# Smaller pieces in a first attention, and another order at two later places, in a four-block attention kernel

**Profile.** The page is one execution under the profiler, slowest core; times in us unless marked ns, Lnnn a source line. Parts: engine busy times, 40 slices in busy tenths (PEclk is TensorE's granted clock), DMA queues, the critical chain, the costliest instruction groups (busy, mean ns, idle before and its releaser), DMA issues.

```text
span 1173.2 us, 24063 instructions
## 1 busy us (share of the span) xinstructions
PE 1062.5 (91%) x8248; PEld 936.7 (80%) x8248; DVE 727.7 (62%) x1747; ACT 715.2 (61%) x2080; POOL 317.5 (27%) x440
## 2 busy tenths in 40 slices
PE   7998897789978999999998989999999989778788
PEld 5776675677758979999998868999998979667588
DVE  7777574667886645555555645555555585667773
ACT  2776765677884456666655546666665452689852
POOL 5232543756540012211111103111112112143311
PEclk9999899899999999999999999999999999899899
DMA  5211011011101021111001101011111110100100
GB/s 171 66 46 41 22 43 33 15 23 27 45 20 53 19 90 46 46 46 46 19 29 68 46 1 57 35 46 46 46 46 37 37 54 1 48 18 19 48 10 28
DMA packets 29853, 48.09 MB, mean 41 GB/s; under 512 B 6627, under 2 KB 20389, under 8 KB 29734
## 3 DMA queue, kind: packets, MB, share of 16 engines
q1 hardware_dynamic: 29638, 46.49, 12.7%
q10 hardware_dynamic: 96, 0.07, 0.0%
HBM read 36.54 MB, written 1.05 MB: 32 GB/s over the span
## 4 chain that ended last, share of the span: by engine, by line
PE 66%; DVE 12%; ACT 10%; issue 7%; POOL 2%; SPq 1%; DMA 1%; ACTq 0%; DVEq 0%; POOLq 0%
PE ps L764 14%; PE ps L765 14%; PE ps L766 14%; PE ps L1008 4%; PE ps L984 4%; PE ps L1146 3%; ACT pt L1270 2%; PE ps L993 2%; PE ps L909 2%; DVE nm L1806 2%; PE ps L1133 1%; PE ps L1124 1%; PE ps L932 1%; DVE nmax L1609 1%; POOL pt L1857 1%
## 5 line engine op out<-in xcount | busy, mean ns | idle before, releaser
L1857 POOL TENSOR_TENSOR pt<-pt,prec 128x256 f32<-128x256 f32 (+1 forms) x224 | 180.8, 808 | 628.2 <-DVE prec L1678 500.4
L1325 ACT ACTIVATE pt<-ps,nmax 128x129 f32<-128x129 f32 x256 | 92.1, 366 | 101.0 <-DVE nmax L1670 100.2
L764 PE MATMUL ps<-rs 128*128 128x256 f32 x480 | 142.8, 298 | 4.1 <-DVE rs L1692 2.8
L1471 DVE TENSOR_TENSOR rs<-wraw,rs 128x256 fp32r<-128x256 f32 (+2 forms) x116 | 68.8, 595 | 124.5 <-ACT rs L1201 124.1
L765 PE MATMUL ps<-rs 128*128 128x256 f32 x480 | 135.9, 283 | 0.0
L766 PE MATMUL ps<-rs 128*128 128x256 f32 x480 | 135.8, 283 | 0.0
L1270 ACT ACTIVATE pt<-ps,nmax 128x256 f32<-128x256 f32 (+1 forms) x256 | 105.1, 423 | 42.6 <-DVE nmax L1609 42.3
L764 PE MATMUL ps<-ht,rs 128*128 128x256 f32 (+1 forms) x304 | 107.6, 354 | 9.0 <-DVE ht L1521 3.0
L766 PE MATMUL ps<-ht,rs 128*128 128x256 f32 (+1 forms) x304 | 101.4, 333 | 0.0
L765 PE MATMUL ps<-ht,rs 128*128 128x256 f32 (+1 forms) x304 | 101.3, 333 | 0.0
L764 PEld LDWEIGHTS ps<-rs 128*128 128x128 f32 x480 | 91.8, 191 | 7.9 <-DVE rs L1692 4.8
(11 more groups left out here) (206 smaller groups left out, 2998.8 us busy)
## 6 DMA issues: line engine op xcount, KB each, us to landing
wraw<-in_packs SPq DMA_DIRECT2D x52, 512.0 KB, 3.8
rs<-rs SPq DMA_DIRECT2D x222, 32.0 KB, 1.9
bvr<-in_l2rows SPq DMA_DIRECT2D x16, 256.0 KB, 4.6
rs<-rs SPq DMA_DIRECT2D x96, 16.0 KB
row<-in_rows SPq DMA_DIRECT2D x2, 640.0 KB, 4.9
XH<-in_packs SPq DMA_DIRECT2D x2, 512.0 KB, 4.0
out<-X SPq DMA_DIRECT2D x4, 256.0 KB, 2.1
X<-in_x SPq DMA_DIRECT2D x3, 256.0 KB, 3.3
```

Source lines behind the costliest of these rows:

```text
L764: nc.tensor.matmul(dst, w[0], m[1], start=start, stop=False)
L1325: last = nc.scalar.activation(prob[:, g % PROBS, k * D:k * D + P + 1], ps[:, S_BANK + g % 2, k * D:k * D + P + 1], ACT.Exp, bias=nmax[:, g ...
L1471: last = nc.vector.tensor_tensor(dst[1], src, f32(dst[0]), ALU.subtract)
L1857: nc.gpsimd.tensor_tensor(pr, pr, prec[:, u % 4, 0:nh].unsqueeze(2).broadcast_to([P, nh, keys]), ALU.mult)\
```

**Starting point.**

| | before |
|---|---|
| median of three runs | 1173.12 us |
| the profiled execution's own time | 1175.04 us |
| its span | 1173.2 us |
| mean granted TensorE clock | 0.978 |
| TensorE matmul busy | 1062.5 us, 91% |
| weight load busy | 936.7 us, 80% |
| VectorE busy | 727.7 us, 62% |
| ScalarE busy | 715.2 us, 61% |
| GpSimd busy | 317.5 us, 27% |
| chain that ended last | PE 66%, DVE 12%, ACT 10%, issue 7% |

**Reference program.**

```python
def _masked_instance_norm(x, mask):              # L0
    m = mask.astype(x.dtype)
    x = x * m
    n_valid = jnp.sum(m, axis=-1, keepdims=True)
    mean = jnp.sum(x, axis=-1, keepdims=True) / n_valid
    var = jnp.sum(x * x, axis=-1, keepdims=True) / n_valid - mean * mean
    x = (x - mean) / jnp.sqrt(jax.nn.relu(var) + EPS)
    return x * m
...
mean = jnp.einsum('bhqk,bhkd->bhqd', attn, v)
ex2 = jnp.einsum('bhqk,bhkd->bhqd', attn, v * v)
std = jnp.sqrt(jax.nn.relu(ex2 - mean * mean))
out = (_masked_instance_norm(x, mask) * std + mean) * mask.astype(x.dtype)
...
attn = jax.nn.softmax(scores, axis=-1)           # L1 and L3
attn_out = jnp.einsum('bhqk,bhkd->bhqd', attn, v)
hidden = attn_out @ out_w + out_b + residual
```

**Change tried.** In L0, the statistics of rows 1 to 7 are put at other ticks, and the six small operations that turn sums into variances, which stood directly behind the eighth statistics, become six events at ticks 74 to 79. Each result step of two rows becomes two steps of one row, two ticks apart. In L1, the transposes' copy (T) of a unit is put in front of the output sums (OUT) where both fall into one unit. In L3, the first key stack is put in front of the first query stack, and the transposed copy of the second pair of normalised rows goes from before the first scores to behind the second scores. One entry leaves a table of fill matmuls.

```diff
...
 L1_START = 140
 
 COVER = {("R", 54): 7, ("R", 125): 10, ("R", 126): 4, ("R", 127): 11}
-SEAM_COVER = {("nT", "L2nm", 0): 5, ("nT", "L2nm", 2): 6, ("pq", "L3", 0): 6, ("S", "L3", 2): 9}
+SEAM_COVER = {("nT", "L2nm", 0): 5, ("nT", "L2nm", 2): 6, ("S", "L3", 2): 9}
 
 LATE = {"L1": ("dq", "dk", "w", "nT"),
         "L3": ("dq", "dk", "pq", "pk", "OUT", "WO", "dv", "w", "nT")}
...
         put(16 * b + (1 if b else 4), "dv", b)
         put(16 * b + (4 if b else 5), "vq", b)
         if b:
-            put(10 * b, "xs", b)
+            put((10, 26, 30, 42, 46, 58, 62)[b - 1], "xs", b)
         put(87 + b if b < 4 else 72 + 8 * b, "xn", b)
         put(16 * b + 30, "OUT", b)
         put(16 * b + 32, "vr", b)
+    for k in range(6):
+        put(74 + k, "xf", k)
     put(3, "m2", 0)
     put(84, "sq", 0)
     put(86, "rs", 0)
...
     put(52, "w", "L1att1")
     put(119, "w", "L1sel0")
     put(121, "w", "L1sel1")
-    for k, (dev, mul, res, lat) in enumerate([(84, 91, 95, 119), (None, 93, 99, 123), (150, 152, 155, 160), (None, 154, 158, 164)]):
+    for k, (dev, mul, res, lat) in enumerate([(84, 91, 95, 119), (None, 93, 99, 123), (150, 152, 155, 160), (None, 154, 159, 164)]):
         if dev:
             put(dev, "dev", k // 2)
         put(mul, "mul", k)
-        put(res, "res", k)
+        for half in range(2):
+            put(res + 2 * half, "res", k, half)
         put(lat, "nT", "lat", k)
     put(131, "zk", 0)
     put(138, "zk", 1)
...
         put(total + 5 + k, "w", f"{ph}w2_1", 2 * k, 2)
     put(total + 4, "up", 0, 2)
     if ph == "L3":
+        put(1, "nT", "L3n1", 1)
         put(6, "nT", "L3n1", 2)
         put(10, "nT", "L3n1", 3)
         yield ("dk", 0, 0)
...
     else:
         for _, e, k in dense:
             yield (e, 0, k)
-    for _, e, k in prep:
+    for _, e, k in prep if ph == "L1" else prep[::-1]:
         yield (e, 0, k)
-    if ph == "L3":
-        yield ("nT", "L3n1", 1)
     for u in range(total + T_LAG + 4):
         s, r = divmod(u, per_step)
         if u < total:
...
             yield ("T", u - T_LAG)
         if w >= 0 and w < total and w % U == U - 1:
             yield ("PV", w // U)
-            if w % per_it == per_it - 1:
+            if ph == "L3" and w % per_it == per_it - 1:
                 yield ("OUT", w // per_it)
         if ph == "L1" and 0 <= u - T_LAG < total:
             yield ("T", u - T_LAG)
+        if ph == "L1" and 0 <= w < total and w % per_it == per_it - 1:
+            yield ("OUT", w // per_it)
 
         for it in range(c["iters"]):
             if w == (it + 1) * per_it + ((WO_LATE if ph == "L3" else 1) if it + 1 < c["iters"] else 0):
...
             def prep(ph, e, s, gi, a):
 
                 it, m = divmod(s, STEPS)
-                if s == 0 and e == "pq":
+                if s == 0 and e == ("pq" if ph == "L1" else "pk"):
                     pe.wait_ge(a["mask"], 1)
                     if ph == "L1":
                         taken(pe, "L1sel0")
...
                         for i in range(2):
                             last = nc.tensor.matmul(bank[:, gi * D:(gi + 1) * D], sel[:, 4 * (g % 4) + i, :], dq[i][:, g // 4, :],
                                                     start=i == 0, stop=i == 1)
-                    j_full(last, (a["stA"], nA * s + 1))
+                    j_full(last, (a["stA"], nA * s + (2 if (ph, s) == ("L3", 0) else 1)))
                     return
                 g = 2 * m
                 dst = bank[:, 0:2 * ATT[ph]["keys"]]
...
 
                 last = nc.tensor.matmul(dst.rearrange("p (m n) -> p m n", m=2)[:, :, 0:P], indr[:, :], mb13[:, 2 * it * P:(2 * it + 2) * P],
                                         start=False, stop=True, skip_group_check=True)
-                j_full(last, (a["stA"], nA * s + 2 + gi), (a["stD"], nD * s + 1 + gi))
+                j_full(last, (a["stA"], nA * s + (1 if (ph, s) == ("L3", 0) else 2)), (a["stD"], nD * s + 1))
 
             def att(ph, e, i, *k):
 
...
 
             def x_stats(b):
 
-                if b < B:
-                    if b == 0:
-                        link(nc.vector.tensor_reduce(sd[:, 2, :], mt8[:, :, :], AX.X, ALU.add))
-                    if b == 0:
-                        dve.wait_ge(x0_in, 32)
-                    else:
-                        dve.wait_ge(x_in[b // 2], 32)
-                    link(nc.vector.tensor_tensor_reduce(ms[:, 0, b, :], X[:, b, :], mt8[:, b, :], 1.0, 0.0, ALU.mult, ALU.add,
-                                                        sd[:, 3, b:b + 1]))
-                    last = nc.vector.tensor_tensor_reduce(ms[:, 1, b, :], ms[:, 0, b, :], ms[:, 0, b, :], 1.0, 0.0, ALU.mult, ALU.add,
-                                                          sd[:, 4, b:b + 1])
-                    if b == B - 1:
-                        link(last)
-                    else:
-                        last.then_inc(l0stat, 1)
-                    return
-                link(nc.vector.reciprocal(sd[:, 2, :], sd[:, 2, :]))
-                link(nc.vector.tensor_tensor(mv[:, :, 0], sd[:, 3, :], sd[:, 2, :], ALU.mult))
-                link(nc.vector.tensor_tensor(sd[:, 4, :], sd[:, 4, :], sd[:, 2, :], ALU.mult))
-                link(nc.vector.tensor_tensor(sd[:, 5, :], mv[:, :, 0], mv[:, :, 0], ALU.mult))
-                link(nc.vector.tensor_tensor(sd[:, 4, :], sd[:, 4, :], sd[:, 5, :], ALU.subtract))
-                nc.vector.tensor_scalar(sd[:, 0, :], sd[:, 4, :], 0.0, None, ALU.max).then_inc(l0stat, 2)
+                if b == 0:
+                    link(nc.vector.tensor_reduce(sd[:, 2, :], mt8[:, :, :], AX.X, ALU.add))
+                    dve.wait_ge(x0_in, 32)
+                else:
+                    dve.wait_ge(x_in[b // 2], 32)
+                link(nc.vector.tensor_tensor_reduce(ms[:, 0, b, :], X[:, b, :], mt8[:, b, :], 1.0, 0.0, ALU.mult, ALU.add,
+                                                    sd[:, 3, b:b + 1]))
+                last = nc.vector.tensor_tensor_reduce(ms[:, 1, b, :], ms[:, 0, b, :], ms[:, 0, b, :], 1.0, 0.0, ALU.mult, ALU.add,
+                                                      sd[:, 4, b:b + 1])
+                if b == B - 1:
+                    link(last)
+                else:
+                    last.then_inc(l0stat, 1)
+
+            def x_factors(k):
+
+                if k == 0:
+                    link(nc.vector.reciprocal(sd[:, 2, :], sd[:, 2, :]))
+                elif k == 1:
+                    link(nc.vector.tensor_tensor(mv[:, :, 0], sd[:, 3, :], sd[:, 2, :], ALU.mult))
+                elif k == 2:
+                    link(nc.vector.tensor_tensor(sd[:, 4, :], sd[:, 4, :], sd[:, 2, :], ALU.mult))
+                elif k == 3:
+                    link(nc.vector.tensor_tensor(sd[:, 5, :], mv[:, :, 0], mv[:, :, 0], ALU.mult))
+                elif k == 4:
+                    link(nc.vector.tensor_tensor(sd[:, 4, :], sd[:, 4, :], sd[:, 5, :], ALU.subtract))
+                else:
+                    nc.vector.tensor_scalar(sd[:, 0, :], sd[:, 4, :], 0.0, None, ALU.max).then_inc(l0stat, 2)
 
             def att(ph, e, i, *k):
 
...
                     x_stats(i)
                     if i == 0:
                         key_mask(slice(D, B * D))
-                    if i == B - 1:
-                        x_stats(B)
+                elif e == "xf":
+                    x_factors(i)
                 elif e == "m2":
                     second_mask()
                 elif e == "rs":
                     dve.wait_ge(l0sq, 1)
                     nc.vector.reciprocal(sd[:, 3, :], sd[:, 1, :]).then_inc(l0n, 1)
                 elif e == "res":
-                    two = slice(2 * i, 2 * i + 2)
+                    b = 2 * i + k[0]
                     dve.wait_ge(l0mul, i + 1)
-                    link(nc.vector.tensor_tensor(X[:, two, :], X[:, two, :], ms[:, 0, two, :], ALU.add))
-                    nc.vector.tensor_tensor(X[:, two, :], X[:, two, :], mt8[:, two, :], ALU.mult).then_inc(fin, 2)
+                    link(nc.vector.tensor_tensor(X[:, b, :], X[:, b, :], ms[:, 0, b, :], ALU.add))
+                    nc.vector.tensor_tensor(X[:, b, :], X[:, b, :], mt8[:, b, :], ALU.mult).then_inc(fin, 1)
                 elif e == "dq" and i == 0:
                     bank = j_take()
                     dve.wait_ge(Z["xq"], 1)
```

**Estimate beforehand.** The prediction took a chain of short steps alternating between TensorE and VectorE as the bound, so TensorE's idle holes count. About 2 + 2.5 + 1.5 = 6 us less gave 1167.3 us, range 1163.0 to 1171.3.

**Effect.** New time over old: 0.9961, so close to no change.

| | before | after |
|---|---|---|
| median | 1173.18 us (4 runs, 1172.62 to 1173.58) | 1167.95 us (4 runs, 1166.30 to 1168.75) |
| ratio to before | | 0.9961, 95% interval 0.9948 to 0.9973 |
| the profiled execution's own time | 1175.04 us | 1168.75 us |
| its span | 1173.2 us | 1167.0 us |
| mean granted clock of the span | 0.978 | 0.979 |

A forecast was written before the change was run, and what follows sets the result against it.

The forecast's parts named there:

- First attention: TensorE's 2.17 us hole behind the eighth statistics block: 1.4 us credited, plus half of the slow value matmuls' extra 1.28; 2 us.
- Halved result rows: Result steps of the first attention cut in two: same work in more instructions, costing nothing to half a microsecond.
- Second attention: Transposed copy put into VectorE's 1.5 us wait for ScalarE; TensorE idles 3.4 us in three iterations; 2.5 us credited.
- Last attention: Key stack fills TensorE's 2.11 us wait, transposed copy leaves the first scores, third scores come earlier; part returns: 1.5 us.
- The removed fill entry: Table entries of fill matmuls, never looked up for these events, so removing them costs nothing.
- The strongest way to the other side: Blocks at ticks 30, 46, 62, operations at 74 to 79 and the copy delay maxima, giving back 6 us plus 2: 1175 us.

**Why the prediction was right in its total and wrong in terms of its sum.**

The forecast was 6 us less, 1167.3 us with a range of 1163.0 to 1171.3 (6 us under the 1173.12 us of before is 1167.1, a slip of 0.2); the measured median is 1167.95 us, 5.2 us less, ratio 0.9961 (0.9948 to 0.9973). The main cause is the first attention: with its statistics and six factor operations moved and nothing else, the kernel took 1169.10 us against 1171.96 us, ratio 0.9972 (0.9959 to 0.9985), 2.9 us of the 5.2. Together with the last attention's order they gave 1167.73 against 1172.11 us, 4.4 us, which is the whole gain within its uncertainty.

Below, lead means the start of the same instruction in two traces, one minus the other.

**First attention, forecast 2 us: measured 2.9 us.** The picture was right: the eighth statistics and six small chained operations held VectorE in front of four score maxima, and TensorE, with no free bank, stood 2.17 us. With them spread the wait is gone. With the six operations alone moved, the wait was 0.96 us and the time 2.1 us less. What the hole cost was priced less well. The forecast credited 1.4 us for the hole and 0.6 for slow matmuls behind it. The traces between 59.66 and 122.18 us of before say: with the same order, the hole of 2.18 us and a clock that held (32 value matmuls in 1.93 us instead of 3.2), the lead was 1.6 us; with the six operations moved 2.0; with the statistics too 2.4. So at an equal clock the new order is worth 0.8 us, half of it from the six, and the fall of the clock behind the hole 1.6 us. That fall was in two of three traces with the long hole and in none of the eight others, but the mean clock of all runs hardly differs (0.9808 against 0.9809). That the hole brings the fall in most executions would explain the 2.9 us; it is not shown.

One cause the forecast did not name: of the old block's 3.3 us, 1.1 were a meeting with GpSimd. The statistics' first operation took 1.54 us beside a GpSimd operation that ran from 101.56 to 102.84 us, and 0.41 us at its new place.

**Halved result rows, forecast nothing to half a microsecond: measured nothing, but only beside the new order of the second attention.** With it the kernel took 1167.35 us with whole rows and 1167.17 us with halved ones on one chip. Without it the ratio to before was 0.9958 with whole rows and 0.9986 with halved ones (two chips), about 3 us. The reason "the same work in more instructions" was not the right one. Halves that met GpSimd's work took 0.78 and 1.38 us instead of 0.42 and 0.43, TensorE stood 1.91 us behind them, and the lead over the trace of before shrank by 1.8 us near 150 us in all three traces with halved rows, and in none of the three that differ from those by whole rows. What gives that back is shown only in part: in both traces of the changed kernel the clock did not fall near 350 us, at the end of the second attention, and in both with whole rows and the same order it did, and the stretch took 1.2 us more.

The Trainium skill, SBUF — State Buffer, section "SBUF: two separate sides", states that VectorE and GpSimd share one pair of ports as an exclusive lock, also for a VectorE operation with two SBUF inputs against a GpSimd operation that reads SBUF, and that the one that starts second is blocked until the first has ended. The traces agree that it ends only behind the other: GpSimd's operations ended at 149.85, 151.26 and (before) 102.84 us, and VectorE's, begun while they ran, at 150.13, 151.54 and 103.12, each 0.28 us later; that is less than the 0.41 to 0.43 us that they take alone.

**Second attention, forecast 2.5 us: this is the term that failed.** The wait was read rightly: VectorE waited 1.5 us for ScalarE with the transposed copy behind it, and TensorE's 1.1 us per iteration vanished in every trace with the new order. But alone it took 1171.79 us against 1171.96 us, and with whole result rows it was worth 0.4 us (1167.35 against 1167.73 us on one chip). The lead that the trace shows, 2.2 us by 334 us and 1.7 by 346, goes elsewhere, and what went with it is the granted clock: 0.9769 against 0.9809 of before over 12 and 29 runs, and 0.9772 against 0.9808 in the other pair. A difference of 0.004 over 1167 us is 9.3 us more at the lower of the two levels (0.004 x 1167 / 0.5). What that costs can be estimated from the runs: over all 144 timed runs of the experiments, runs of one kernel were longer by 0.36 us (0.25 to 0.47) for each 0.001 of lower clock, so 0.004 is about 1.4 us, an estimate.

In the changed kernel itself, with halved rows, putting this order back left 1.1 us of the gain (ratio 0.9986, interval 0.9973 to 0.9998), so there it is worth 3 us or more, though on different chips. The clock goes the other way in that pair: 0.9781 over 12 runs without the order, 0.9807 over six with it. By the same estimate that is 0.9 us on top of the saved waits. So waits of about 2 us and the clock account roughly for all three pairs, but why the clock falls in two of them and rises in the third stays open: nothing here tells beforehand in which direction a turned pair of events moves the clock.

**Last attention, forecast 1.5 us: measured 0.9 us** alone (1171.09 against 1171.96 us, ratio 0.9987, 0.9977 to 0.9997; 1.5 us lies inside that interval). The key stack fills the query stack's wait, the first exponentials start earlier, and part returns as forecast: the transposes put behind the second scores wait 1.83 us for a bank, and the third scores 1.36 us for moved key rows, a wait that the forecast did not name.

The removed fill entry was never looked up, so nothing could come of it. The strongest way to the other side, displaced maxima on the alternating chain, did not come: no wait of TensorE above 1.2 us that was not there before appeared in the first attention up to 150 us. Of the ticks it named, 30 was no new place.

So the total came out well by luck: one term was 2.3 us too high, one 0.6 too high, one 0.9 too low. The three parts measured alone add to 3.9 us by the medians and 4.9 us by the ratios, against 5.2 and 4.6 for the whole; these agree within the uncertainty of the runs.

**What to carry to other kernels.**

In a kernel where two engines take turns, look for a chain of small dependent operations that stands as one block ahead of what the other engine waits for: taking 1.2 us of tiny operations out of one tick and putting one between each pair of maxima took 2.1 us off the whole kernel (interval 1.1 to 3.8), though the trace shows only 0.4 us of it at an equal clock. The length of a hole is not its price: a hole of 2.2 us went away here for 0.8 us of lead at an equal clock. A wait taken out of a stretch that runs near full load is worth its length only if the granted clock holds: compare the mean clock of many runs beside their times before counting it. And where a piece of vector work is moved or cut, check which GpSimd operations stand at its old and at its new place. Before reading a gain off two traces, look at a third whose kernel leaves that stretch alone: here such a trace had a lead of 2.3 us that no change had made.

**What the runs showed of the hardware.**

- The granted clock depended on the order of the work, not only on chance. With one pair of events turned round the mean of the runs went from 0.9809 to 0.9769 (29 and 12 runs) and from 0.9808 to 0.9772 (5 and 5), and in a third pair, on different chips, the other way, from 0.9781 to 0.9807 (12 and 6).
- With the same order of work in the first attention, one trace had the clock at 1.00 from 105 to 112 us and 32 value matmuls in 1.93 us, two had 0.76 and 3.21 and 3.32 us; the first was 1.6 us ahead of both behind it.
- At the end of the second attention, between 343 and 355 us, the clock fell in seven of eleven profiles, and the stretch from 345.86 to 359.28 us of before then took 0.8 to 1.8 us more; it did not in the other four, both of the changed kernel among them.
- A VectorE operation of 128 x 256 with two inputs in SBUF took 0.43 us undisturbed and 1.38 us against a GpSimd operation of 1.33 us; the first statistics operation of the eighth row took 1.54 us at tick 70, beside a GpSimd operation of 1.28 us, and 0.41 us at its new place.
- Two VectorE operations of 128 x 512 took 1.37 us together, four of 128 x 256 take 1.70 us undisturbed (0.42 and 0.43 us, twice): cutting them costs about 0.3 us.
